# Causal masks directly behind each unit's matmuls, in an attention and feed-forward kernel

### What does this kernel compute?

```python
def reference(x, Wq, Wk, Wv, Wo, bo, lut, gate_idx, up_idx, down_idx):
    xn = layernorm(x)                                    # x: (4, 1024, 256) f32
    q = (xn @ Wq).reshape(b, s, 16, 16)                  # 16 heads of 16; k and v alike
    scores = einsum('bqhd,bkhd->bhqk', q, k)
    scores = where(tril(ones((s, s))), scores, -inf)     # causal
    attn = softmax(scores / sqrt(16))
    ctx = einsum('bhqk,bkhd->bqhd', attn, v).reshape(b, s, 256)
    attended = ctx @ Wo + bo
    h = silu(xn @ lut[gate_idx].T) * (xn @ lut[up_idx].T)    # 688 wide
    return x + attended + h @ lut[down_idx].T
```

### Which lines change?

Within a beat, the masks of a unit now follow that unit's matmuls, ahead of the second unit's. The masks of both kinds alternate by half: maxima half 0, scores half 0, maxima half 1, scores half 1. Before, the masks of the pair of maxima and then those of the pair of scores stood behind the matmuls of both units. The semaphore for a maxima pair is still raised once, by its last mask; that of each scores unit by its own last mask.

```diff
@@ -680,16 +680,15 @@
                             mm = score_matmul(r2, g2, u + k, o)
                             if o == ns - 1 and not diags:
                                 mm.then_inc(s_done, 1)
-                if masks:
-                    cols = [(o + 1) * MU[PAIR * i][2] - P for o in range(nm)]
+
                     for half in range(2):
-                        for p in range(PAIR):
-                            mm = masked(diagonal_blocks(ps_m[i % MBANKS][:, p], cols), mask_qk, p, half)
-                    mm.then_inc(m_done, 1)
-                if diags:
-                    cols = [EU[u][o][4] for o in diags]
-                    for half in range(2):
-                        for k in range(PAIR):
+                        if masks:
+                            cols = [(o + 1) * MU[PAIR * i][2] - P for o in range(nm)]
+                            mm = masked(diagonal_blocks(ps_m[i % MBANKS][:, k], cols), mask_qk, k, half)
+                            if k and half:
+                                mm.then_inc(m_done, 1)
+                        if diags:
+                            cols = [EU[u][o][4] for o in diags]
                             mm = masked(diagonal_blocks(unit_bank(r2, g2, u + k), cols), mask_kq, 1 - k, half)
                             if half:
                                 mm.then_inc(s_done, 1)
```

### What did one profiled run look like?

One profiled execution on the slowest core, in us unless ns is written; L12 is line 12 of the kernel. 1 busy time (PEld: TensorE's weight loads), 2 busy tenths in 40 slices (PEclk: granted clock), 3 DMA queues, 4 the chain that ended last, 5 costly groups with the idle time before them and its releaser, 6 DMA issues.

```text
span 789.8 us, 16093 instructions
## 1 busy us (share of the span) xinstructions
PE 720.0 (91%) x6208; PEld 474.0 (60%) x6208; DVE 533.7 (68%) x657; ACT 440.4 (56%) x801; POOL 492.4 (62%) x187
## 2 busy tenths in 40 slices
PE   3998989898898898899899898888999999999998
PEld 2886655444444444444444444444468988998897
DVE  5677886777787777777777778778126654466353
ACT  3664426666677667667666667667942332324322
POOL 3530799999999999999999999000007441343220
PEclk9999987999999999999999999999999999999999
DMA  8899984526427516626625724700053334313400
GB/s 266 290 333 371 345 276 69 76 57 113 70 55 122 85 52 111 84 61 101 113 42 92 122 38 87 122 30 29 34 172 113 97 110 136 113 67 92 133 27 27
DMA packets 69824, 93.47 MB, mean 118 GB/s; under 512 B 24352, under 2 KB 47232, under 8 KB 69760
## 3 DMA queue, kind: packets, MB, share of 16 engines
q1 hardware_dynamic: 66048, 88.94, 46.1%
q10 hardware_dynamic: 3712, 3.67, 1.6%
HBM read 53.94 MB, written 38.01 MB: 116 GB/s over the span
## 4 chain that ended last, share of the span: by engine, by line
PE 72%; ACT 8%; DVE 8%; DMA 7%; issue 3%; SPq 1%; POOL 1%; DVEq 0%; ACTq 0%; POOLq 0%
PE ps L526 26%; PE ps L713 18%; PE ps L620 16%; ACT ering L879 8%; PE ps L606 5%; PE ps L631 5%; DVE mx L998 5%; DMA qk_parts<-parts 3%; DMA xin<-in_L_attn_x 2%; DMA context<-ctx_sb 1%; DMA per_sum<-one_over_sums 1%; SPq L408 1%; DVE xn L940 1%; DVE stat L926 1%; PE ps L699 0%
## 5 line engine op out<-in xcount | busy, mean ns | idle before, releaser
L998 DVE TENSOR_REDUCE mx<-ps 128x2 f32<-128x1024 f32 (+2 forms) x320 | 350.7, 1116 | 99.1 <-PE ps L606 54.3
L879 ACT ACTIVATE ering<-ps 128x512 f32<-128x512 f32 x576 | 306.9, 613 | 143.8 <-PE ps L606 111.1
L620 PE MATMUL ps<-kst,qst 48*128 48x512 f32 (+3 forms) x768 | 234.6, 408 | 47.9 <-ACT ering L879 30.5
L1158 POOL TENSOR_SCALAR lut_tmp<-idx,lut_b 128x1408 f32<-128x1408 int32 (+1 forms) x45 | 232.6, 5168 | 4.6
L620 PEld LDWEIGHTS ps<-kst,qst 48*128 48x128 f32 x768 | 113.1, 189 | 187.1 <-DVE mx L998 69.3
L631 PE MATMUL ps<-qst,kst 50*128 50x512 f32 (+3 forms) x768 | 222.0, 393 | 0.9 <-ACT ering L879 0.9
L713 PE MATMUL ps<-ering,vg 128*32 128x512 f32 (+3 forms) x1536 | 163.2, 513 | 1.0 <-ACT ctx_sb L885 0.5
L1160 POOL TENSOR_TENSOR wf<-wf,lut_tmp 128x1408 f32<-128x1408 f32 (+1 forms) x45 | 147.8, 3284 | 3.8
L631 PEld LDWEIGHTS ps<-qst,kst 50*128 50x128 f32 x768 | 112.7, 189 | 9.5 <-ACT ering L879 7.4
L897 ACT ACTIVATE gated<-ps 128x512 f32<-128x512 f32 (+1 forms) x48 | 28.6, 597 | 115.5 <-PE ps L526 115.5
L1054 DVE TENSOR_TENSOR hid<-ps,gated 128x512 f32<-128x512 f32 x40 | 27.7, 692 | 83.2 <-ACT gated L897 83.1
(11 more groups left out here) (88 smaller groups left out, 952.6 us busy)
## 6 DMA issues: line engine op xcount, KB each, us to landing
qk_parts<-parts SPq DMA_DIRECT2D x32, 512.0 KB, 8.3
qst<-qk_parts SPq DMA_DIRECT2D x96, 128.0 KB, 4.7
kst<-qk_parts SPq DMA_DIRECT2D x96, 128.0 KB, 7.1
context<-ctx_sb SPq DMA_DIRECT2D x16, 512.0 KB, 6.6
xn_turned<-xt SPq DMA_DIRECT2D x8, 512.0 KB, 8.4
v_rows<-v_sb SPq DMA_DIRECT2D x8, 512.0 KB, 7.1
vg<-v_rows SPq DMA_DIRECT2D x32, 128.0 KB, 6.2
xt<-xn_turned SPq DMA_DIRECT2D x8, 512.0 KB, 3.2
```

The costliest lines, as they stand in the source:

```text
L620: return nc.tensor.matmul(ps_m[i % MBANKS][:, p, o * w:(o + 1) * w], qst[r][rows, heads[o] // PAIR, qb * P:(qb + 1) * P], kst[r][rows, hea ...
L879: nc.scalar.activation(ering[:, u % ERING], unit_bank(r, g, u), ACT.Exp, scale=SCALE).then_inc(exp_done, 1)
L998: nc.vector.tensor_reduce(dst, ps_m[i % MBANKS][:, :, 0:n * w].rearrange("p e (h k) -> p e h k", k=w), AX.X, ALU.max).then_inc(reduced, 1)
L1158: then(nc.gpsimd.tensor_scalar(dst, idx[:, c0:c1], float(v), lut_b[:, v:v + 1], ALU.is_equal, ALU.mult))
```

### What were the times without the change?

| what | before |
|---|---|
| time, median of 3 (lowest to highest) | 791.21 us (789.78 to 792.88) |
| the profiled execution: its own time, its span | 791.59 us, 789.8 us |
| busy: TensorE, its weight loads | 720.0 us, 474.0 us |
| busy: VectorE, ScalarE, GpSimd | 533.7 us, 440.4 us, 492.4 us |
| TensorE line 606, masks for the maxima, 768 matmuls | 59.3 us |
| TensorE line 606, masks for the scores, 640 matmuls | 52.1 us |
| chain that ended last: TensorE, ScalarE, VectorE, DMA | 72%, 8%, 8%, 7% |

### Did it help?

The kernel now needs 1.6% less time.

The changed kernel takes 778.37 us (median of 4, 777.83 to 781.14) against 792.05 us (median of 4, 789.78 to 793.83) for the kernel before: ratio 0.9836, with a 95% interval of 0.98 to 0.9872. The gain is 13.7 us.

The account below looks back on a forecast made before the run. The prediction took TensorE to bound the kernel while the 16 groups of heads run. It set 16 us of waits won against 4 us of mask cost, net 12 us, and forecast 779 us, with 770 to 789 us as the range.

Parts of the forecast that it names:

- TensorE bounds the group loop, so only its idle time can be won: While the 16 groups run, TensorE is busy 98.12 of 110 us; the change wins only its idle time there.
- In a beat with masks on the score blocks the exponential begins 0.25 us sooner: With the first unit's masks behind its own matmuls, the exponential no longer waits for the second unit's matmuls: 0.25 us sooner.
- Three quarters of TensorE's 81 waits for the exponential win 0.25 us each, 16 us over all groups: TensorE's waits for a score bank, in beats with diagonal score blocks: 60 x 0.25 = 15 us, 16 over all groups.
- The two masks of a unit, on the same rows of the array, now stand one behind the other, where masks of two units alternated: 4 us: Cost in TensorE's stream: about 0.05 us in each of some five beats of score masks alone per group, 4 us.
- The maxima end no sooner, so VectorE gives nothing: The maxima's semaphore still stands behind the second unit, so the maxima end no sooner; no gain counted.
- The sum of 12 us: Net gain for the whole kernel: 16 us won from waits less 4 us for masks on the same rows.
- The strongest way to the other side: Same-row order costs 0.2 us or more in about twelve beats per group, 38 us, part of waits moving to VectorE; about 805 us.

### Why was the prediction right?

The main cause of the measured gain is that the first scores unit of a pair with diagonal blocks is released to ScalarE before the second unit's matmuls instead of behind them. The number that shows it: with every instruction in the changed order but that release put back to the end of the pair, the kernel took 796.48 us, 1.0072 of before (1.003 to 1.0115), where the changed kernel is at 0.9836 (0.98 to 0.9872). A group of heads takes 29.05 us before, 27.98 us after and 29.52 us with the release put back. (A beat is one step of the loop within a group: a pair of units for the row maxima and mostly a pair of scores units.)

Point by point:

- **TensorE bounds the group loop, so only its idle time can be won.** Right. An undisturbed group is 1.07 us shorter and TensorE's wait for the exponential is 1.6 us shorter (2.0 to 0.4 us); VectorE and ScalarE are busy as before, within 0.4 us.
- **In a beat with masks on the score blocks the exponential begins 0.25 us sooner.** Right. In the beat where it was read off, it begins 0.64 us after the beat's start instead of 0.87 us, 0.23 us sooner. That is the net of two things: the sooner release brings 0.34 us (with the release put back it begins at 0.98 us), and the split of the masks takes 0.11 us.
- **Three quarters of TensorE's 81 waits for the exponential win 0.25 us each, 16 us over all groups.** Too small for what the release is worth. Put back alone, it cost 1.54 us in a group, 25 us over 16. It was four of the six waits in a group, not three quarters, and these four, 1.49 us together, vanished whole instead of shrinking by 0.25 us each. In the group loop as a whole the waits fell from 28.0 us (81 pieces) to 8.9 us (28 pieces).
- **The two masks of a unit, on the same rows of the array, now stand one behind the other, where masks of two units alternated: 4 us.** Too small as well. With the release put back, the split alone costs 0.47 us in a group (29.52 - 29.05), 7.5 us over 16 undisturbed groups; that kernel as a whole was 4.7 us longer than before. The prediction counted the five beats of a group with score masks alone and left out the seven with maxima masks alone; to move the maxima masks alone lengthened a group by 0.18 us (29.23 us). In the beat that was read off, the kernel before begins the next beat's matmuls like this:

```profile
412.10 0.47 PE L620 MATMUL ps<-kst,qst 48*128 48x512 f32 x1
412.11 0.47 PE L631 MATMUL ps<-qst,kst 50*128 50x512 f32 x1
```

  After the beat's start at 411.46 that is 0.64 and 0.65 us. In the changed kernel they come at 401.88 and 401.96, 0.65 and 0.73 us after the start at 401.23: the maxima matmul hardly moves, the scores matmul on the other half of the rows comes 0.08 us later. Five times 0.08 us would be 0.4 us in a group, an estimate from this one beat; how the 0.47 us are spread over the beats isn't shown. The Trainium skill, page "TensorE: Matmul & The Clock Gate", section "The mechanism" (of Part 3), says that a weight load overlaps a matmul in work only if it goes to other rows of the array; each mask has its own weight load, and by that rule two masks of one unit queue where two units alternate. The trace agrees: four masks on both halves of the rows took 0.26 us before (at 412.03), two masks on one half took 0.26 us as well (at 401.58).
- **The maxima end no sooner, so VectorE gives nothing.** Right. TensorE's wait for VectorE is 12.5 us before and 13.0 us after, and with the maxima masks alone moved the kernel took 793.71 us (1.001, 0.9978 to 1.0041).
- **The sum of 12 us.** That it came within 2 us of the measured 13.7 us is in part luck. Both terms were too small, 16 for 25 us and 4 for 7.5 us, and part of the split was counted twice, since the 0.25 us sooner proved to be the net with the split in it. In undisturbed groups the change is worth 1.07 us each, 17 us in all, and something that the prediction did not name took 3 to 4 us of it: 15 groups at 1.07 us would be 16.05 us, and 11.74 us were found between the first and the last transpose. Of the missing 4.3 us, 4.0 us stand in groups that ran partly at 1.2 GHz, three of them after (together 5.9 us longer than three undisturbed ones) and one before (1.9 us longer).

The strongest way to the other side was a cost of 0.2 us or more from serial masks in twelve beats of a group, with about 805 us. The cost exists, but it is 0.47 us in a whole group and not 2.4 us. Its time does not follow from its terms either: 38 us lost against 16 us won, from 791 us, make 813 us.

### What carries over to other kernels?

Where an engine works off a pair and another engine waits for the first half, look at where the semaphore of that half is raised: here the release alone brought the exponential 0.34 us forward in a beat and was worth 1.54 us in a group of 28 us, and moving the work without the release made the kernel slower (796.48 against 791.81 us). Follow the loop to its end (matmul, mask, exponential, free bank, next matmul) and count the idle time of the bounding engine in it, piece by piece; a piece can vanish whole and not only shrink by the time saved ahead of it. To split a clump of small matmuls into two is not free: what overlapped across rows of the array may stand in line afterwards (here 0.47 us in a group), so set that price against the gain.

### What did the runs show of the hardware?

The granted clock falls to 1.2 GHz for short stretches in the group loop, in different groups in different executions. In the kernel after, slices of 2 us around such a fall read as follows (windows: length, busy us of each engine, clock, DMA share, GB/s):

```profile
300.32:302.32 2.00, 2.00 (x22) 1.10 (x20) 1.03 (x2) 1.26 (x3) 1.92 (x2) 1.00 0.50 117
302.32:304.32 2.00, 1.18 (x8) 0.52 (x7) 1.66 (x2) 2.00 (x5) 2.00 (x1) 0.95 0.01 2
304.32:306.32 2.00, 2.00 (x16) 0.72 (x14) 1.76 (x2) 1.47 (x3) 1.90 (x2) 0.50 0.00 0
306.32:308.32 2.00, 2.00 (x16) 1.05 (x16) 0.25 (x2) 0.52 (x2) 2.00 (x1) 0.70 0.03 8
```

TensorE was busy 1.18 of 2 us before the clock fell to half. A gap of that size, behind VectorE, stands in undisturbed groups too (busy 1.22 us) and leaves the clock alone:

```profile
379.34:381.34 2.00, 1.22 (x19) 0.99 (x17) 1.28 (x2) 1.57 (x3) 1.90 (x2) 1.00 1.05 131
```

The gap ahead of the fall is one more, at another place, where undisturbed groups have a smaller one. In the timeline of the kernel after, first the group with the fall, then the same place of an undisturbed one:

```profile
302.14 0.59 ACT L884 COPY ctx_sb<-ps 128x512 f32<-128x512 f32 x1 [0.43 <-DMA context<-ctx_sb]
...
303.28 0.50 PE L620 MATMUL ps<-kst,qst 48*128 48x512 f32 x1 [0.74 <-ACT ering L878]
```

```profile
387.48 0.59 ACT L884 COPY ctx_sb<-ps 128x512 f32<-128x512 f32 x1
...
388.62 0.50 PE L620 MATMUL ps<-kst,qst 48*128 48x512 f32 x1 [0.26 <-ACT ering L878]
```

ScalarE waited 0.43 us for the DMA that stores an earlier part of the context before it could copy the next one, the exponential behind the copy came later, and TensorE stood idle 0.74 us instead of 0.26 us. From 130 us on, behind the first group's start, the group loops of the six profiled executions have eleven such waits and five falls of the clock. Each fall stands within 3 us behind such a wait; six waits, of up to 0.93 us, have no fall behind them. So the wait goes with the fall, and what else decides stays open. The group with the fall took 29.85 us instead of 27.98 us. The profiled execution of before has one group of this kind (30.98 us), the one with the release put back has none, and the one after has three (30.03, 29.85 and 29.97 us). The clock moves the time of one and the same kernel: of the 17 executions of the kernel before, the one at a mean clock of 0.989 took 790.38 us and the one at 0.974 took 799.57 us. Whether a denser stream of matmuls brings more of these stretches stays open: the three profiled executions with the gain have mean clocks of 0.981, 0.987 and 0.987 and three, none and none of these groups, those without it 0.986, 0.989 and 0.984 and one, none and one.
